# New instruction orders for a two-layer attention and mixture kernel, with half of w2 ahead of a packing transfer and eps on VectorE

### What is the reference?

```python
# x: (16, 256, 128) f32; every block is x + block(layernorm(x))
attn0:  Q, K, V = x @ W (16 heads of 8); softmax(Q K^T / sqrt(8)) V; heads @ W_out
ffn0:   gates = entmax_1.5(x @ Wr + br)          # 8 experts, root by bisection
        h = relu(x @ W1[e] + b1[e])              # 128 -> 512
        out = sum_e gates[:, e] * (h @ W2[e] + b2[e])
attn1:  q, k, v = split(x @ qkv_w.T + qkv_b); rotary(q), rotary(k)
        softmax(q k^T / sqrt(8)) v; @ out_w.T + out_b
ffn1:   (silu(x @ wg.T) * (x @ wu.T)) @ wd.T     # int32 weights / 127, 128 -> 384 -> 128
```

### What was edited?

Every order table gets new slots, with new PSUM banks. The gap in the entmax table between the step ahead of GpSimd's root and the step behind it goes from 69 and 70 slots to 140 and 176. The matmuls that only keep TensorE busy go from 30 to 39. GpSimd's clears of the packed operands and values stand elsewhere, `pack1` from slot 60 to 373. The conversion of the last weights is still ahead of the root of batch 0's second layernorm. Two of w2's four pieces are issued ahead of batch 1's first packing transfer. VectorE adds eps to the variance behind its statistics, and the tile that held eps is gone.

```diff
@@ order tables, core of it
 ENTMAX_AT = {
-    (0,): [1538, 1588, 1596, 1613, 1622, 1630, 1638, 1647, 1655, 1664, 1733, 1742, 1750, 1759, 1767, 1775, 1784, 1792, 1801],
-    (1,): [2681, 2690, 2698, 2715, 2742, 2750, 2759, 2767, 2775, 2784, 2854, 2862, 2870, 2879, 2887, 2896, 2904, 2912, 2921],
+    (0,): [1629, 1637, 1646, 1663, 1671, 1679, 1688, 1696, 1705, 1713, 1853, 1861, 1870, 1878, 1886, 1895, 1903, 1912, 1920],
+    (1,): [2776, 2784, 2792, 2839, 2847, 2855, 2864, 2872, 2881, 2889, 3065, 3073, 3082, 3090, 3126, 3134, 3143, 3151, 3160],
...
-POOL_AT = {('top', 0): 22, ('pack1', 0): 60, ('root0', 0): 161, ('values', 1): 199, ('pack0', 1): 219, ('root0', 1): 295,
-    ('values', 0): 332, ('top', 1): 352, ('w1_lo', 0): 538, ('w1_lo', 1): 587, ('w1_lo', 2): 637, ('w1_lo', 3): 686,
-    ('w1_lo', 4): 735, ('w1_lo', 5): 785, ('w1_lo', 6): 987, ('w1_lo', 7): 1101, ('ffn_weights', 0): 1301, ('rootM', 0): 1368,
+POOL_AT = {('top', 0): 22, ('pack0', 1): 60, ('root0', 0): 190, ('values', 0): 221, ('values', 1): 286, ('top', 1): 306,
+    ('root0', 1): 344, ('pack1', 0): 373, ('w1_lo', 0): 466, ('w1_lo', 1): 534, ('w1_lo', 2): 591, ('w1_lo', 3): 640,
+    ('w1_lo', 4): 689, ('w1_lo', 5): 762, ('w1_lo', 6): 811, ('w1_lo', 7): 896, ('ffn_weights', 0): 1401, ('rootM', 0): 1457,
...
-WARM_AT = [38, 51, 64, 78, 91, 104, 117, 130, 144, 157, 170, 183, 196, 240, 326, 570, 1029, 4086, 4099, 4112, 4223, 4592, 5298, 5311,
-    5324, 5337, 5492, 5506, 5519, 5566]
+WARM_AT = [38, 51, 64, 78, 91, 104, 117, 130, 144, 157, 170, 183, 196, 210, 223, 261, 346, 662, 675, 934, 987, 1284, 1298, 1531, 1544,
+    4163, 4177, 5145, 5248, 5307, 5384, 5499, 5512, 5525, 5538, 5551, 5565, 5578, 5616]
@@ loads
-            def load_weight(dst, w):
+            def load_weight(dst, w, pieces=range(LOADS)):
                 cols = NCH * P // LOADS
-                for n in range(LOADS):
+                for n in pieces:
...
             load(second[:, :], t["second"], S["second_loaded"])
+            load_weight(w2, "w2", range(LOADS // 2))
             if (0, 1) not in PACKED_BY_PE:
                 pack_parts(0, 1)
-            load_weight(w2, "w2")
+            load_weight(w2, "w2", range(LOADS // 2, LOADS))
@@ root on GpSimd
-                pool.wait_ge(S["ln_step"][n], LN_STEPS * (b + 1))
-                g.tensor_tensor(var_eps[n][b][:, :], mean_var[n][b][:, :, 1], eps[:, :], ALU.add).then_inc(S["ln_var"][n], 1)
                 pool.wait_ge(S["ln_var"][n], b + 1)
@@ norm_stats on VectorE
                     v.bn_aggr(mean_var[n][b][:, c, :], stats[n][b][:, c, :]).then_inc(S["ln_step"][n], 1)
+                dve.wait_ge(S["ln_step"][n], LN_STEPS * (b + 1))
+                v.tensor_scalar(var_eps[n][b][:, :], mean_var[n][b][:, :, 1], EPS, None, ALU.add).then_inc(S["ln_var"][n], 1)
```

More of the change, by code:

```diff
@@ L69 @@
 SCORES_AT = {
[4 rows of a table removed]
[4 rows of a table added]
 }
 SCORE_BANKS = {
[4 rows of a table removed]
[4 rows of a table added]
 }
 EXPS_AT = {
[4 rows of a table removed]
[4 rows of a table added]
 }
 EXP_BANKS = {
[4 rows of a table removed]
[4 rows of a table added]
 }
 VALUES_AT = {
[L98 to L101, removed]
+    (0, 0): [759, 881, 1042, 1124],
+    (0, 1): [1375, 1442, 2279, 2314],
+    (1, 0): [4198, 4409, 4729, 4813],
+    (1, 1): [5004, 5085, 5186, 5269],
 }
 VALUE_BANKS = {
[L105 to L108, removed]
+    (0, 0): [6, 6, 6, 5],
@@ L109 @@
+    (0, 1): [7, 6, 5, 7],
+    (1, 0): [6, 4, 6, 6],
+    (1, 1): [7, 7, 6, 5],
 }
 HIDDEN_AT = {
[4 rows of a table removed]
[4 rows of a table added]
 }
 HIDDEN_BANKS = {
-    (0,): [7, 5, 4, 6, 7, 5, 5, 7, 7, 6, 7, 6, 5, 5, 6, 5, 4, 6, 5, 6, 7, 4, 6, 5, 4, 6, 4, 6, 4, 6, 7, 6],
-    (1,): [5, 7, 6, 5, 7, 6, 7, 5, 6, 5, 6, 7, 5, 6, 5, 7, 6, 4, 5, 7, 6, 7, 6, 7, 6, 7, 6, 4, 4, 7, 6, 5],
+    (0,): [4, 6, 7, 5, 4, 7, 5, 4, 7, 4, 4, 6, 4, 5, 5, 7, 5, 6, 5, 7, 4, 5, 6, 5, 7, 6, 5, 5, 4, 5, 4, 5],
+    (1,): [7, 4, 5, 7, 4, 5, 7, 5, 6, 7, 7, 6, 4, 7, 4, 5, 7, 5, 4, 7, 6, 4, 7, 4, 5, 4, 6, 7, 5, 7, 6, 4],
@@ L121 @@
 }
 RESULTS_AT = {
[4 rows of a table removed]
[4 rows of a table added]
 }
 RESULT_BANKS = {
-    (0,): [4, 5, 4, 7, 6, 7, 5, 4],
-    (1,): [5, 4, 4, 4, 5, 4, 5, 4],
-}
-SINGLE_AT = {('P0x', 0): 223, ('P0qk', 0): 271, ('P0v', 0): 305, ('q00', 0): 347, ('k00', 0): 369, ('k03', 0): 387, ('k01', 0): 397,
[11 rows of a table removed]
-SINGLE_BANKS = {('P0x', 0): 7, ('P0qk', 0): 6, ('P0v', 0): 7, ('q00', 0): 5, ('k00', 0): 4, ('k03', 0): 7, ('k01', 0): 6,
[9 rows of a table removed]
+    (0,): [6, 5, 7, 4, 6, 4, 7, 6],
+    (1,): [4, 5, 5, 6, 5, 7, 4, 5],
+}
+SINGLE_AT = {('P0x', 0): 243, ('P0qk', 0): 291, ('P0v', 0): 326, ('q00', 0): 367, ('q01', 0): 390, ('k00', 0): 399, ('q03', 0): 408,
[11 rows of a table added]
@@ L159 @@
+SINGLE_BANKS = {('P0x', 0): 7, ('P0qk', 0): 6, ('P0v', 0): 7, ('q00', 0): 5, ('q01', 0): 4, ('k00', 0): 7, ('q03', 0): 6,
[9 rows of a table added]
 MAXIMA_AT = {
[4 rows of a table removed]
[4 rows of a table added]
 }
 PROBS_AT = {
[4 rows of a table removed]
[4 rows of a table added]
 }
 HEADS_AT = {
[L174 to L177, removed]
+    (0, 0): [857, 926, 1116, 1169],
+    (0, 1): [1421, 1488, 2325, 2359],
+    (1, 0): [4243, 4458, 4790, 4858],
+    (1, 1): [5050, 5173, 5262, 5315],
 }
 RELUS_AT = {
[4 rows of a table removed]
[4 rows of a table added]
 }
@@ L187 @@
 GATINGS_AT = {
-    (0,): [1817, 1844, 1993, 2133, 2402, 2555, 2719, 2925],
-    (1,): [2990, 3113, 3350, 3519, 3741, 3798, 3939, 4066],
-}
-SCALAR_AT = {('P0x', 0): 248, ('P0qk', 0): 316, ('P0v', 0): 354, ('q00', 0): 380, ('k00', 0): 398, ('k03', 0): 413, ('k01', 0): 429,
[3 rows of a table removed]
-    ('rope_q', 0): 3265, ('rope_k', 0): 3283, ('GT', 1): 3601, ('P1x', 1): 4233, ('rope_q', 1): 4375, ('rope_k', 1): 4400,
[3 rows of a table removed]
-VECTOR_AT = {('places', 0, 0): 271, ('places', 0, 1): 277, ('places', 0, 2): 282, ('places', 0, 3): 288, ('places', 0, 4): 293,
[14 rows of a table removed]
@@ L217 @@
-STATS_AT = {('0', 0): 127, ('0', 1): 241, ('M', 0): 1334, ('M', 1): 2456, ('1', 0): 2952, ('1', 1): 4093, ('F', 0): 5282,
-    ('F', 1): 5452}
-APPLY_AT = {
-    ('0', 0): [200, 215],
-    ('0', 1): [373, 388],
-    ('M', 0): [1410, 1425],
-    ('M', 1): [2529, 2578],
-    ('1', 0): [3025, 3040],
-    ('1', 1): [4183, 4198],
-    ('F', 0): [5355, 5370],
-    ('F', 1): [5525, 5541],
+    (0,): [1937, 1963, 2091, 2223, 2477, 2650, 2808, 3003],
+    (1,): [3176, 3203, 3406, 3574, 3762, 3855, 3996, 4137],
+}
@@ new lines @@
+SCALAR_AT = {('P0x', 0): 269, ('P0qk', 0): 336, ('P0v', 0): 357, ('q00', 0): 400, ('q01', 0): 412, ('k00', 0): 424, ('w1_hi', 0): 439,
[3 rows of a table added]
+    ('rope_q', 0): 3365, ('rope_k', 0): 3393, ('GT', 1): 3656, ('P1x', 1): 4307, ('rope_q', 1): 4445, ('rope_k', 1): 4471,
[3 rows of a table added]
+VECTOR_AT = {('places', 0, 0): 247, ('places', 0, 1): 288, ('places', 0, 2): 294, ('places', 0, 3): 299, ('places', 0, 4): 305,
[14 rows of a table added]
+STATS_AT = {('0', 0): 151, ('0', 1): 253, ('M', 0): 1384, ('M', 1): 2554, ('1', 0): 3030, ('1', 1): 4163, ('F', 0): 5274,
+    ('F', 1): 5506}
@@ L229 @@
+APPLY_AT = {
+    ('0', 0): [221, 236],
+    ('0', 1): [394, 409],
+    ('M', 0): [1488, 1503],
+    ('M', 1): [2624, 2672],
+    ('1', 0): [3099, 3114],
+    ('1', 1): [4259, 4274],
+    ('F', 0): [5343, 5359],
+    ('F', 1): [5576, 5591],
 }
 ENTMAX_AT = {
-    (0,): [1538, 1588, 1596, 1613, 1622, 1630, 1638, 1647, 1655, 1664, 1733, 1742, 1750, 1759, 1767, 1775, 1784, 1792, 1801],
-    (1,): [2681, 2690, 2698, 2715, 2742, 2750, 2759, 2767, 2775, 2784, 2854, 2862, 2870, 2879, 2887, 2896, 2904, 2912, 2921],
-}
@@ L236 @@
-POOL_AT = {('top', 0): 22, ('pack1', 0): 60, ('root0', 0): 161, ('values', 1): 199, ('pack0', 1): 219, ('root0', 1): 295,
[4 rows of a table removed]
-    ('rootF', 1): 5486}
-SYNC_AT = {('pack1', 0): 3301, ('store', 0): 5757, ('store', 1): 5799}
-WARM_AT = [38, 51, 64, 78, 91, 104, 117, 130, 144, 157, 170, 183, 196, 240, 326, 570, 1029, 4086, 4099, 4112, 4223, 4592, 5298, 5311,
-    5324, 5337, 5492, 5506, 5519, 5566]
-WARM_BANKS = [0, 0, 0, 0, 0, 0, 0, 0, 0, 0, 0, 0, 0, 0, 0, 6, 4, 6, 4, 4, 4, 6, 0, 0, 0, 0, 0, 0, 0, 0]
+    (0,): [1629, 1637, 1646, 1663, 1671, 1679, 1688, 1696, 1705, 1713, 1853, 1861, 1870, 1878, 1886, 1895, 1903, 1912, 1920],
@@ new lines @@
+    (1,): [2776, 2784, 2792, 2839, 2847, 2855, 2864, 2872, 2881, 2889, 3065, 3073, 3082, 3090, 3126, 3134, 3143, 3151, 3160],
+}
+POOL_AT = {('top', 0): 22, ('pack0', 1): 60, ('root0', 0): 190, ('values', 0): 221, ('values', 1): 286, ('top', 1): 306,
[4 rows of a table added]
+    ('rootF', 1): 5545}
+SYNC_AT = {('pack1', 0): 3411, ('store', 0): 5812, ('store', 1): 5853}
+WARM_AT = [38, 51, 64, 78, 91, 104, 117, 130, 144, 157, 170, 183, 196, 210, 223, 261, 346, 662, 675, 934, 987, 1284, 1298, 1531, 1544,
+    4163, 4177, 5145, 5248, 5307, 5384, 5499, 5512, 5525, 5538, 5551, 5565, 5578, 5616]
@@ L250 @@
```

(4 more changed lines are left out.)

### What does the profiler show before the change?

The page is one execution under the profiler, slowest core; times in us unless marked ns, Lnnn a source line. Parts: engine busy times, 40 slices in busy tenths (PEclk is TensorE's granted clock), DMA queues, the critical chain, the costliest instruction groups (busy, mean ns, idle before and its releaser), DMA issues.

```text
span 161.1 us, 3239 instructions; the slowest of 8 cores (155.1 to 161.1 us)
## 1 busy us (share of the span) xinstructions
PE 149.0 (92%) x1234; PEld 114.1 (71%) x1234; DVE 93.8 (58%) x241; ACT 87.0 (54%) x167; POOL 37.1 (23%) x50
## 2 busy tenths in 40 slices
PE   7988999998499999999989999999899999998893
PEld 2465555464499998899978999999467655455682
DVE  6749755886570711343555731952969998116792
ACT  3079667776153886245634283545548767671330
POOL 7945920414416000021344200000410000002200
PEclk9999557999857999999999999999999998589999
DMA  5991159991000000000000050000000000000002
GB/s 129 207 291 69 63 167 190 310 336 35 0 6 0 0 0 0 4 0 0 4 0 0 0 184 15 2 4 2 0 0 4 0 0 4 0 0 0 0 4 65
DMA packets 4350, 8.45 MB, mean 52 GB/s; under 512 B 368, under 2 KB 2672, under 8 KB 4336
## 3 DMA queue, kind: packets, MB, share of 16 engines
q1 hardware_dynamic: 4336, 8.25, 17.7%
HBM read 6.41 MB, written 0.26 MB: 41 GB/s over the span
## 4 chain that ended last, share of the span: by engine, by line
PE 63%; DVE 13%; DMA 7%; POOL 5%; ACT 4%; SPq 4%; issue 2%; POOLq 0%; DVEq 0%; ACTq 0%
PE pair L619 17%; DMA wd<-in_wd 7%; PE pair L591 6%; DVE top L943 5%; PE pair L603 5%; PE pair L569 5%; PE pair L604 4%; PE pair L607 4%; PE pair L579 3%; SPq L471 3%; PE pair L676 2%; POOL ent_t L845 2%; ACT probs L734 2%; PE pair L556 2%; PE pair L637 2%
## 5 line engine op out<-in xcount | busy, mean ns | idle before, releaser
L734 ACT ACTIVATE hidden<-pair,second 128x256 f32<-128x256 f32 x64 | 27.3, 474 | 29.3 <-PE pair L607 26.8
L943 DVE TENSOR_REDUCE top<-pair 128x4 f32<-128x1024 f32 x32 | 38.2, 1217 | 7.3 <-PE pair L556 7.1
L734 ACT ACTIVATE probs<-pair 128x1024 f32<-128x1024 f32 x32 | 32.4, 1025 | 8.6 <-PE pair L569 7.9
L619 PE MATMUL pair<-w,hidden 128*128 128x128 f32 x256 | 33.9, 281 | 1.0 <-DVE x L957 1.0
L619 PEld LDWEIGHTS pair<-w,hidden 128*128 128x128 f32 x256 | 31.6, 197 | 1.6 <-DVE x L957 1.2
L603 PE MATMUL pair<-xM_hi,w_hi 128*128 128x256 f32 x64 | 21.3, 333 | 0.0
L957 DVE SCALAR_TENSOR_TENSOR x<-pair,gates,x 128x128 f32<-128x128 f32 x32 | 9.7, 345 | 17.9 <-PE pair L619 17.6
L591 PE MATMUL pair<-probs,val 128*32 128x256 f32 x256 | 19.2, 429 | 0.4 <-ACT probs L734 0.3
L607 PE MATMUL pair<-xM_lo,w_hi 128*128 128x256 f32 x64 | 18.8, 294 | 0.0
L604 PE MATMUL pair<-xM_hi,w_lo 128*128 128x256 f32 x64 | 18.8, 294 | 0.0
L569 PE MATMUL pair<-pack 32*128 32x256 f32 x128 | 17.4, 373 | 0.9 <-ACT probs L734 0.6
(11 more groups left out here) (117 smaller groups left out, 178.7 us busy)
## 6 DMA issues: line engine op xcount, KB each, us to landing
w<-in_w SPq DMA_DIRECT2D x8, 512.0 KB, 8.5
pack<-qk_parts SPq DMA_DIRECT2D x6, 256.0 KB, 2.6
third<-in_third SPq DMA_DIRECT2D x1, 898.0 KB, 11.3
wgu<-in_wgu SPq DMA_DIRECT2D x1, 384.0 KB, 10.8
first<-in_first SPq DMA_DIRECT2D x1, 256.5 KB, 2.9
x<-in_x SPq DMA_DIRECT2D x2, 128.0 KB, 3.3
out<-x SPq DMA_DIRECT2D x2, 128.0 KB, 1.9
wd<-in_wd SPq DMA_DIRECT2D x1, 192.0 KB, 11.8
```

What stands on the lines that cost most here:

```text
L619: last = mm(banks[WORK_BANKS["result", b, e][0]][:, tile * P:(tile + 1) * P], hidden[:, (NCH * b + c) % RING, tile * P:(tile + 1) * P], w2 ...
L734: return nc.scalar.activation(dst, src, func, **kw)
L943: v.tensor_reduce(top[b][:, g, :, columns_of].rearrange("p c j -> p j c"), pair_banks("score", l, b, g, p), AX, ALU.max).then_inc(S["max_d ...
```

### How long did it take before?

| | |
|---|---|
| runs of the kernel | 162.96 and 171.39 us |
| the profiled execution | 162.99 us |
| its span, slowest core (core 5) | 161.1 us, mean granted clock 0.926 |
| shortest core (core 7) | 155.1 us, clock 0.989 |
| PE busy | 149.0 us (92%) |
| DVE busy | 93.8 us (58%) |
| ACT busy | 87.0 us (54%) |
| POOL busy | 37.1 us (23%) |
| data moved | 8.45 MB |

### What happened to the run time?

Faster: a run takes 7.5% less time than it did.

The kernel went from 163.72 us (median) to 151.69 us. The ratio is 0.9255, with a 95% interval of 0.9224 to 0.9286. The prediction was 159.8 us, range 156.3 to 163.8: right in direction, far too small. Six of the 11 runs after lie between 151.27 and 151.69 us, with 1.0 to 1.8 us between the slowest and the shortest core; in the other five, 154.34 to 157.84 us, a single core has a lower mean clock (0.956 to 0.978) and is 4.0 to 7.7 us behind the shortest, and they are left out of the ratio. In 14 further executions of the kernel before, 3.9 to 8.9 us lay between these two cores.

A forecast was written before the change was run, and what follows sets the result against it. TensorE, busy almost throughout, was taken to set the time by its idle and half-clock stretches; savings of 1.8, 0.3, 1 and 1 us sum to 4.1, 3.2 kept: 163.0 becomes 159.8 us, range 156.3 to 163.8.

The forecast's parts named there:

- the first mechanism: Batch 0's second layernorm: GpSimd's root stands behind the weight conversion, which waits for the last transfer; VectorE idles 2.37 us.
- the late stretch: Half clock between 135 and 145 us in the kernel before, cited only as an example costing over 3 us.
- The clock of the slowest core: Ten microseconds at two thirds clock after batch 0's second layernorm: about 3 us shorter at full clock, 1 us taken.
- The wait behind the last landing: VectorE's wait at batch 0's second layernorm: 1.8 us of 2.4 us saved, the conversion ending before the statistics.
- Half of w2 ahead of the packing transfer: 1.05 MB, about 3.4 us of transfer, issued earlier; the last landing comes near 35.3 us.
- the hole in the transfers: From 12 to 20 us only 69 and 63 GB/s move, against 310 and 336 later; early w2 fills it.
- The entmax gap: Entmax root takes 3.35 us from VectorE, twice; new slots leave over 3 us for other work: 1 us gained.
- eps on VectorE: Takes 0.28 us out of each root but adds a VectorE instruction; 0.3 us in all.
- Layer 1 has slack that already takes in some lateness: Layer 1 absorbs part of the gain, so 3.2 us of 4.1 us are kept on the slowest core.
- the new orders would put half-clock stretches in new places: Rival: a ten-microsecond half-clock stretch costs over 3 us, giving 164.5 us or more; slower by over 2% 0.11.

### Why was the prediction wrong in size?

The direction was right, and so was the first mechanism; the time came out at 151.69 us where 159.8 us was forecast. The prediction added up 4.1 us and kept 3.2. Between the slowest cores of the two traces (161.1 and 149.8 us) lie 11.3 us. The main cause is that GpSimd no longer holds up batch 0's second layernorm behind the last weight transfer: 3.8 us for the wait, and 1.5 us for the half-clock stretch that followed it. Another 3.0 us are a second half-clock stretch, at 134 to 142 us, that is gone; 1.5 us are a wider gap around GpSimd's entmax root; and 1.5 us are other moves in the order tables. Two steps of the prediction failed most: the wait was priced at half its size, and the late stretch was given no term.

- **The clock of the slowest core: 4.5 us, where 1 us was taken.** The prediction priced one half-clock stretch, the one behind the wait, at 3 us if all of it went, and counted a third. That stretch cost 1.5 us: from its root in batch 0's expert block to the one in batch 1's, the slowest core took 31.00 us and the shortest 29.50 us. The other 3.0 us are the late stretch, at a granted clock of 0.58, which the prediction named only as an example of what a new order might bring. The stage that holds it took 33.09 and 33.13 us on the two cores that had it and 30.12 to 30.15 us on the six that had not. A third stretch of the slowest core, from 16 to 26 us at 0.50, adds nothing to the 11.3 us: the slowest core reached its root 1.5 us behind the shortest in both kernels.
- **The wait behind the last landing: 3.8 us, where 1.8 us was taken.** The prediction read that VectorE waits for a root that GpSimd cannot start before a conversion, which itself waits for the last transfer. That is so. With the conversion moved behind the root in the kernel before and every transfer left alone, the shortest core went from 155.1 to 151.3 us in the traces (by 3.5 us between the medians of all recorded executions) and the time from 163.92 to 159.87 us. The size was wrong because it was read on the slowest core, which reached that point late by its own half clock (statistics ready at 38.2 us) and so waited least, 2.37 us. Core 7, the shortest, had its statistics at 35.7 us and waited 3.3 us, core 2 nearly 5 us. A half-clock stretch follows this wait on all eight cores before, and with the conversion moved none begins between 38 and 50 us.
- **The matmuls that only keep TensorE busy got no term, though the diff showed them.** With eight of them, between 16 and 39 us, taken out of the kernel after, it took 157.99 us, with the shortest core where it had been (148.1 us) and half-clock stretches on five cores of eight in the first 50 us. That they do not show in the 11.3 us has a reason: before, every core waited for the last landing, and that hid most of what the early stretches cost. With the wait alone removed, cores with a long early stretch reached the root at 38.83 to 39.87 us and the others at 35.59 to 36.53 us. So, on this reading, these matmuls keep what the removed wait gives from being lost again on the slowest core. What they would do in the kernel before by themselves was not tried.
- **Half of w2 ahead of the packing transfer filled the hole in the transfers**, as forecast: in the kernel before, alone, it took the shortest core from 155.1 to 152.1 us, and the conversion behind the last transfer started at 32.66 to 35.15 us, where the prediction had the landing near 35.3 us. In the kernel after it is worth only 1.5 us (153.2 us with all of w2 put back, against 151.7 us) and nothing on the shortest core, since the new order also issues the packing transfer 2.5 us earlier. The two do the same job in part.
- **The entmax gap: 1.5 us, where 1 us was taken.** With the gap made short again the kernel after took 153.23 us, and VectorE waited 3.35 us for GpSimd's root. Behind that wait stood batch 0's last expert update and its layernorm. The prediction counted this wait twice; in the kernel before only batch 1's root caused it. On the slowest core batch 0's step (52.36 us) followed other work of VectorE and did not wait for GpSimd.
- **eps on VectorE: forecast as 0.28 us for each root, measured at about 0.07 us.** Before, a root that waited for nothing else started 0.35 us after the variance was ready (71.53 to 71.88 us); after, 0.28 us (36.43 to 36.71 us). Two hand-overs between the engines became two others, and the add took 0.17 us in place of 0.20 us. Its part of the forecast 0.3 us is next to nothing.
- **"Layer 1 has slack that already takes in some lateness", so 3.2 us of the 4.1 us were kept: that step failed.** The 3.8 us of the wait arrived at the end in full on the shortest core, and of the 2.1 us at the entmax root 1.5 us did.

The 1.5 us of other moves are 6.8 us on the shortest core less 3.8 and 1.5 us. About 0.4 us of it lies ahead of the expert block (its root at 35.59 us with the wait taken away, 35.21 us after), and 0.8 us behind the middle of layer 1: that stage is 2.45 us shorter (30.13 to 27.68 us on core 7), and 1.6 us goes back between the two last layernorms. The tables did that; which of their moves was not tried.

The rivals. The prediction feared that the new orders would put half-clock stretches in new places and make the kernel slower. That did not happen. The opposite, that new tables might end an old stretch, was worth 3.0 us, and the prediction named it nowhere. What ended the stretches has two answers. In the first 50 us it is the missing wait and the added matmuls: with all of w2 put back a stretch begins behind the wait on two cores of eight, and without the eight matmuls early stretches begin on five. In the old order eight such matmuls, added with the wait taken away, left none of the stretches that begin at 14 to 28 us, where four cores had one; that is one execution of each. At 126 to 136 us it comes with the new tables: such a stretch began on 8 of 32 cores in the four traced executions in the old order, and on none of 32 in the four in the new order. Which move of the tables does it stays open. Nor is every core of the kernel after always at full clock: in five of 11 executions one core ended 4.0 to 7.7 us behind the shortest, and no trace shows where it lost them.

The Trainium skill, page "TensorE: Matmul & The Clock Gate", section "HAM oscillation — how this bites in real kernels", describes a wait on a transfer between two stretches of matmuls after which the second starts at half clock. The trace agrees: before, TensorE was busy 0.00 to 1.84 of the 4 us from 38 to 42 us, and all eight cores were at half clock behind it. The same page's section "A second HAM failure mode: psum-queue depth-cycling" tells of short pauses between groups of matmuls that are enough for the clock to come and go. The stretches from 14 us on look like that, as TensorE was still busy for 1.45 of the 2 us in which the clock began to fall; but another core, with 1.46 of 2 us, did not fall.

### What carries over to other kernels?

Where the time is that of the slowest core, read the granted clock of every core by stage before pricing a change: half-clock stretches that strike two or three cores of eight can be worth as much as a wait that all share (3.0 and 3.8 us here). Where a wait hides the lateness of some cores, taking it away brings that lateness to light, and a few matmuls that only keep TensorE busy can decide whether the gain stays. Measure a wait on a core that arrives on time, not on the slowest, which has waited elsewhere already. Look in each engine's program order for an instruction that waits on a transfer ahead of one that the critical path wants: moving it behind was worth as much here as moving the transfer (3.5 us on the shortest core either way, between medians).

### What did the runs show of the hardware?

In one execution, with the conversion moved behind the root, two cores ran the same program with TensorE's busy times within 0.02 us of each other from 12 to 16 us and then parted company: one went on at a granted clock of 1.00, the other fell to 0.50 and stayed there until nearly 26 us, with its TensorE busy all of that time. A stretch at half clock need not lengthen a core either: core 7 before ran at about half clock from 42 to 46 us, and took 29.50 us from its first to its second expert layernorm, where it took 29.48 us at full clock with the conversion moved. The seven cores with 8 to 12 us of it there took 30.35 to 31.16 us. Eight 128 x 512 bf16 matmuls of 0.38 us each, whose result nobody reads, changed the time by 6.3 us when they were taken out of the kernel after (157.99 against 151.69 us).
